# Attention maxima and scores on four 32-column parts of TensorE's array, with TensorE's attention loop written out

## What was changed

Each maximum and each score is multiplied as four products on 32 columns of the array (a score of the last tile, with 65 rows, as three), and only the last of them raises the semaphore. TensorE's loop over the blocks of queries is written out, so its addresses and wait counts are constants. The other engines keep their loops.

```diff
+    COLS = 32
...
                 bank, ago = bank_of(n)
                 mx_free.next()
-                if mx_free.turn is not None or mx_free.n > ago:
+                if mx_free.n > ago:
                     pe.wait_ge(s_mx, mx_free.now() - ago)
...
-                ins = pe.matmul(ps[:, bank, 0:MC], Qs[0:MAXROW, bass.ds(q0, P)], ks[0:MAXROW, h, m0:m0 + MC],
-                                start=True, stop=True)
+                for c0 in range(0, P, COLS):
+                    ins = pe.matmul(ps[c0:c0 + COLS, bank, 0:MC], Qs[0:MAXROW, q0 + c0:q0 + c0 + COLS],
+                                    ks[0:MAXROW, h, m0:m0 + MC], start=True, stop=True, tile_position=(0, c0))
                 ins.then_inc(s_mxmm, 1)
...
-                pe.matmul(ps[0:r, SCB + bank, :], ks[0:ROWS, h, kt * P:kt * P + r],
-                          Qs[0:ROWS, bass.ds((qb & 1) * (H * 512) + h * 512, 512)],
-                          start=True, stop=True).then_inc(s_sc, 1)
+                q0 = (qb & 1) * (H * 512) + h * 512
+                for c0 in range(0, r, COLS):
+                    c1 = min(c0 + COLS, r)
+                    ins = pe.matmul(ps[c0:c1, SCB + bank, :], ks[0:ROWS, h, kt * P + c0:kt * P + c1],
+                                    Qs[0:ROWS, q0:q0 + 512], start=True, stop=True, tile_position=(0, c0))
+                ins.then_inc(s_sc, 1)
...
-                unit(0, 0, 0, nxt=(0, 1), first=True)
-                with pe.Fori(0, QB - 1) as it:
...
-                    unit(1, it, 1, nxt=(it, 2), prep=it + 1)
-                    unit(2, it, 2, nxt=(it, 3))
-                    unit(3, it, 3, nxt=(it + 1, 0))
-                    unit(4, it + 1, 0, nxt=(it + 1, 1), post=True)
-                    turns.close()
-                unit(1, QB - 1, 1, nxt=(QB - 1, 2))
-                unit(2, QB - 1, 2, nxt=(QB - 1, 3))
-                unit(3, QB - 1, 3)
-                weigh(G - 1, KT - 1, (KT * 4 - 1) % 2)
+                for u in range(G * QB):
+                    qb, g = u // G, u % G
+                    unit(u, qb, g, nxt=((u + 1) // G, (u + 1) % G) if u + 1 < G * QB else None, first=(u == 0),
+                         prep=qb + 1 if g == 1 and qb < QB - 1 else None, post=(g == 0 and qb > 0))
+                weigh(G - 1, KT - 1, (KT * G * QB - 1) % 2)
```

More of the change, by code:

```diff
@@ L649, in project_q @@
                 for kc in range(NC):
-                    ins = pe.matmul(ps[:, bank, :], wq[:, kc, c * P:(c + 1) * P], xT[:, kc, bass.ds(qb * 512, 512)],
+                    ins = pe.matmul(ps[:, bank, :], wq[:, kc, c * P:(c + 1) * P], xT[:, kc, qb * 512:(qb + 1) * 512],
                                     start=(kc == 0), stop=(kc == NC - 1))
@@ L689, in score @@
                 sc_free.next()
-                if sc_free.turn is not None or sc_free.n > ago:
+                if sc_free.n > ago:
                     pe.wait_ge(s_exp, sc_free.now() - ago)
-                pe.matmul(ps[0:r, SCB + bank, :], ks[0:ROWS, h, kt * P:kt * P + r],
-                          Qs[0:ROWS, bass.ds((qb & 1) * (H * 512) + h * 512, 512)],
-                          start=True, stop=True).then_inc(s_sc, 1)
+                q0 = (qb & 1) * (H * 512) + h * 512
[4 more added lines that the diff above has]
+                ins.then_inc(s_sc, 1)
             exp_seen = Count()
@@ L827, in attention @@
                 pe.wait_ge(s_kstack[1], 96 * (layer + 1))
-                unit(0, 0, 0, nxt=(0, 1), first=True)
-                with pe.Fori(0, QB - 1) as it:
-                    turns = Turns(it, QB - 1, [
-                        (norm_seen, 4), (qt_seen, NC), (xa_seen, 2), (mrow_seen, 16), (oTc_seen, 2), (mx_free, 256),
-                        (mp_seen, 4 * NR), (sc_free, 52 * 4), (exp_seen, 52 * 4), (osb_seen, 4), (osbT_seen, 4), (stack_seen, 96)])
-                    unit(1, it, 1, nxt=(it, 2), prep=it + 1)
-                    unit(2, it, 2, nxt=(it, 3))
-                    unit(3, it, 3, nxt=(it + 1, 0))
-                    unit(4, it + 1, 0, nxt=(it + 1, 1), post=True)
-                    turns.close()
-                unit(1, QB - 1, 1, nxt=(QB - 1, 2))
-                unit(2, QB - 1, 2, nxt=(QB - 1, 3))
-                unit(3, QB - 1, 3)
-                weigh(G - 1, KT - 1, (KT * 4 - 1) % 2)
+                for u in range(G * QB):
[3 more added lines that the diff above has]
+                weigh(G - 1, KT - 1, (KT * G * QB - 1) % 2)
                 if layer == 0:
```

## What the kernel has to compute

```python
q = (query @ Wq + bq).reshape(B, Nq, NUM_HEADS, HEAD_DIM).transpose(0, 2, 1, 3)
k = (key @ Wk + bk).reshape(B, Nk, NUM_HEADS, HEAD_DIM).transpose(0, 2, 1, 3)
v = (value @ Wv + bv).reshape(B, Nk, NUM_HEADS, HEAD_DIM).transpose(0, 2, 1, 3)
attn = jax.nn.softmax(jnp.einsum('bhqd,bhkd->bhqk', q, k) * SCALE, axis=-1)
out = jnp.einsum('bhqk,bhkd->bhqd', attn, v)
return out.transpose(0, 2, 1, 3).reshape(B, Nq, QUERY_DIM) @ Wo + bo
```

## Where the time went without the edit

| | |
|---|---|
| median of 3 runs | 1919.62 us |
| span of the profiled execution | 1921.9 us |
| time of the profiled execution | 1921.13 us |
| TensorE products busy | 1738.1 us (90%), 9388 instructions |
| TensorE weight loads busy | 728.3 us (38%), 9388 instructions |
| VectorE busy | 1295.1 us (67%) |
| ScalarE busy | 1098.1 us (57%) |
| VectorE maxima (L1274) | 2048, 1047.3 us busy, 0.51 us each |
| scores (L692), maxima (L667), value sums (L708) | 1664, 2048, 3328 instructions |

### One profiled run, no edit

One profiled execution on the slowest core, in us unless ns is written; L12 is line 12 of the kernel. 1 busy time (PEld: TensorE's weight loads), 2 busy tenths in 40 slices (PEclk: granted clock), 3 DMA queues, 4 the chain that ended last, 5 costly groups with the idle time before them and its releaser, 6 DMA issues.

```text
span 1921.9 us, 32629 instructions
## 1 busy us (share of the span) xinstructions
PE 1738.1 (90%) x9388; PEld 728.3 (38%) x9388; DVE 1295.1 (67%) x2879; ACT 1098.1 (57%) x2058; POOL 246.9 (13%) x641
## 2 busy tenths in 40 slices
PE   6599999999999999846999999999999995399997
PEld 4323333333333332423333333333333323266765
DVE  5388886888688885435888868887888844612211
ACT  4147775777677777412477767776777782022221
POOL 3031000100010000100310001001000000124332
PEclk8579998999999999966799989999999997599999
DMA  8900300300030000373012003000300005025341
GB/s 181 138 1 17 34 2 3 50 2 1 3 50 1 1 1 1 61 108 49 1 27 24 2 3 51 2 1 19 34 2 2 1 1 197 22 66 128 75 126 22
DMA packets 52880, 72.58 MB, mean 38 GB/s; under 512 B 4106, under 2 KB 44689, under 8 KB 52562
## 3 DMA queue, kind: packets, MB, share of 16 engines
q1 hardware_dynamic: 46552, 61.90, 17.0%
q0 software_dynamic: 6144, 8.39, 2.5%
HBM read 50.62 MB, written 19.66 MB: 37 GB/s over the span
## 4 chain that ended last, share of the span: by engine, by line
PE 85%; DMA 6%; DVE 3%; ACT 3%; issue 2%; POOL 1%; SPq 1%; ACTq 0%; POOLq 0%; DVEq 0%
PE ps L708 22%; PE ps L667 22%; PE ps L692 20%; PE ps L970 6%; PE ps L989 6%; PE ps L678 2%; PE ps L733 2%; PE ps L650 2%; DMA query_stack<-q_parts_scratch 1%; DMA w_out<-in_L_xattn_Wo_dram 1%; DMA k_parts_scratch<-key_stack 1%; DMA q_parts_scratch<-parts 1%; ACT probs_or_tokens L1075 1%; PE ps L619 1%; PE ps L718 1%
## 5 line engine op out<-in xcount | busy, mean ns | idle before, releaser
L1274 DVE TENSOR_REDUCE max_of_chunks<-ps 128x1 f32<-128x401 f32 x2048 | 1047.3, 568 | 261.9 <-PE ps L667 251.2
L1075 ACT ACTIVATE probs_or_tokens<-ps 128x512 f32<-128x512 f32 (+1 forms) x1664 | 881.2, 598 | 327.3 <-PE ps L692 315.9
L667 PE MATMUL ps<-key_stack,query_stack 96*128 96x401 bf16 x2048 | 679.5, 353 | 31.4 <-DMA query_stack<-q_parts_scratch 30.0
L692 PE MATMUL ps<-query_stack,key_stack 99*128 (+2 forms) x1664 | 616.7, 386 | 24.2 <-issue 11.0
L708 PE MATMUL ps<-probs_or_tokens,values_and_ones 128*32 128x512 f32 (+1 forms) x3328 | 452.9, 612 | 2.7 <-ACT probs_or_tokens L1075 1.4
L667 PEld LDWEIGHTS ps<-key_stack,query_stack 96*128 (+1 forms) x2048 | 199.6, 99 | 552.2 <-DVE max_of_chunks L1274 308.4
L692 PEld LDWEIGHTS ps<-query_stack,key_stack 99*128 99x128 bf16 (+1 forms) x1664 | 164.4, 100 | 207.3 <-ACT probs_or_tokens L1075 50.8
L515 POOL TENSOR_TENSOR max_parts<-zero_column,max_work 128x4 bf16<-128x4 f32 (+1 forms) x96 | 19.9, 208 | 1041.7 <-DVE max_work L1279 1041.7
L970 PE MATMUL ps<-query_stack,key_stack 128*128 128x512 f32 x256 | 115.8, 607 | 0.7 <-ACT query_stack L1185 0.7
L989 PE MATMUL ps<-key_stack 128*128 128x256 f32 x512 | 113.5, 380 | 0.0
L708 PEld LDWEIGHTS ps<-probs_or_tokens,values_and_ones 128*32 128x32 f32 (+1 forms) x3328 | 66.1, 108 | 122.2 <-issue 67.3
(11 more groups left out here) (164 smaller groups left out, 907.5 us busy)
## 6 DMA issues: line engine op xcount, KB each, us to landing
key_stack<-in_L_ffn_W_dram SPq DMA_DIRECT2D x16, 1024.0 KB, 9.6
query_stack<-q_parts_scratch SPq DMA_DIRECT2D x48, 256.0 KB, 9.4
key_stack<-k_parts_scratch SPq DMA_DIRECT2D x24, 400.2 KB, 13.6
q_parts_scratch<-parts SPq DMA_DIRECT2D x24, 256.0 KB, 2.4
k_parts_scratch<-key_stack SPq DMA_DIRECT2D x4, 1200.8 KB, 10.4
x_resident<-in_x_dram SPq DMA_DIRECT2D x1, 2048.0 KB, 10.6
normed_tokens_scratch<-probs_or_tokens SPq DMA_DIRECT2D x4, 512.0 KB, 9.3
out_dram<-x_resident SPq DMA_DIRECT2D x1, 2048.0 KB, 11.8
```

The costliest lines, as they stand in the source:

```text
L667: ins = pe.matmul(ps[:, bank, 0:MC], Qs[0:MAXROW, bass.ds(q0, P)], ks[0:MAXROW, h, m0:m0 + MC], start=True, stop=True)
L692: pe.matmul(ps[0:r, SCB + bank, :], ks[0:ROWS, h, kt * P:kt * P + r], Qs[0:ROWS, bass.ds((qb & 1) * (H * 512) + h * 512, 512)], start=True ...
L1075: act.activation(probs[0:r, par, j, :], ps[0:r, SCB + bank_of(4 * kt + j)[0], :], ACT.Exp, scale=SCALE).then_inc(s_exp, 1)
L1274: dve.tensor_reduce(mpart[:, r, (n - first) // 4, n % 4:n % 4 + 1], ps[:, bank_of(n)[0], 0:MC], AX.X, ALU.max).then_inc(s_mx, 1)
```

## Measured

New time over old: 0.9678, so faster.

The changed kernel takes 1859.79 us (median of 4 runs, 1851.3 to 1862.58) against 1920.38 us. The ratio is 0.9678, 95% interval 0.9653 to 0.9703: 3.2% faster. The profiled execution took 1851.3 us, the fastest of the four, and its span is 1849.4 us.

A forecast was written before the change was run, and what follows sets the result against it. TensorE was taken to set the time in both attention stages. From 1920 us, minus 79 for shape changes, minus 16 for loop turns, plus 25 given back to VectorE: 1850 us, 8 times in 10 between 1795 and 1945.

The forecast's parts named there:

- A step shrinks by 0.19 us: Attention step: going into and out of the value sums' array shape costs 0.09 + 0.10 us, 79 us over 416 steps.
- Four narrow products run side by side in the time of one: TensorE, maxima and scores: 11,000 more pairs of weight load and product, four narrow ones taking the wide one's time.
- The rival, that TensorE cannot be fed that densely: TensorE, maxima and scores: 0.27 us per fourfold product makes the kernel slower, 2075 us; chance of slower 0.23.
- 16 us at the turns of the loop: TensorE's loop turns: 3 us lost, then partly lower clock; four places at 4 us save 16 us.
- VectorE takes 25 us back: VectorE's maxima need 2.5 us of a step shrinking to 2.64 us; with three banks to rotate, 25 us is given back.

## Review

### Why the prediction held, and which terms were off

The forecast was 1850 us (1795 to 1945), faster with a chance of 0.73. Measured were 1859.79 us, and the profiled execution took 1851.3.

**The main cause is the end of TensorE's changes of shape.** Before, the value sums ran on four 32-column parts of the array and all around them on 128 columns. With the loop written out but the wide products kept, the kernel took 1904.56 us; with the narrow products besides, 1859.79. So 45 of the 60 us come from the shape and 15 from TensorE's loop. That it is the change of shape and not the narrow product itself was shown by the kernel with narrow maxima and wide scores: it has 92 changes of shape a unit instead of 2, and took 2098.85 us. Each one costs about 0.1 us (maximum to score 0.28 us with it, 0.17 without). The Trainium skill, TensorEngine Tiling (Array Packing), section Key Properties, says that a change of tiling mode drains the engine while a change of tile does not. The trace agrees in that only the change of shape costs time: 0.28 against 0.17 us.

**A step shrinks by 0.19 us: right.** The forecast read two gaps around a value sum from single starts, 0.09 and 0.10 us, as the price of going into its shape and out of it, 79 us in 416 steps. They shrank by 0.08 and 0.12 us (0.27 to 0.19 and 1.00 to 0.88), the step from 2.84 to 2.64 us and the ordinary unit of 13 steps from 39.26 to 36.75 us. Of these 2.51 us, 2.38 are the shape (39.13 us with the loop written out alone).

**Four narrow products run side by side in the time of one: right.** They take 0.17 us for a maximum and 0.22 for a score. The rival, that TensorE cannot be fed that densely, with 2075 us, did not happen in the steady state: in a step of 2.64 us TensorE gets through some 44 products and their weight loads. (Of the two times from which the rival was priced, 0.32 us for four transposes with a change of shape stands in the rows shown; the 0.22 us without does not.)

**16 us at the turns of the loop: right in size.** 15 us were measured, of them 11 at the turns themselves. Part of the stall at a turn is left: VectorE, whose own loop turns there, stands 3.0 us and TensorE waits 2.1 us for it. With the loops of all engines written out the kernel took 1837.39 us.

**VectorE takes 25 us back: this step failed.** The forecast expected maxima to wait for PSUM banks that VectorE had not yet read, as VectorE would be busy 2.5 of a step of 2.64 us. It took nothing measurable back in ordinary units, which gained the full 2.51 us for 13 steps. Even so the shape did not bring its 79 us: between the first and the last finished sums of the two layers the narrow products saved 47.6 us in the profiled executions, where 30 units at 2.38 us would be 71.4. That the sum nearly held is luck: two terms that the forecast did not have took back 24 us, in place of the 25 us that VectorE did not take. The first, 12.5 us in the profiled execution, is new stalls, shown: the longer stream of TensorE's instructions stands still up to 3.7 us while six loads of the query stack are queued. Starting those loads one by one in the later blocks took the kernel to 1841.79 us. As this is 18 us less, and the 12.5 us are of the fastest of the changed kernel's four executions, the stalls may have cost more in the others, which have no trace. The second is that other wide products now pay for the changes of shape. The transposes of the finished sums start 0.32 us after a score and hold the next score back for 0.59 us, against 0.22 and 0.44 with everything around them wide:

```profile
235.03 0.39 PE L698 MATMUL ps<-query_stack,key_stack 99*32 99x512 bf16 x4
235.35 0.66 PE L724 MATMUL ps<-identity,attn_T 128*128 128x128 f32 x4
235.94 0.40 PE L698 MATMUL ps<-query_stack,key_stack 99*32 99x512 bf16 x4
```

```profile
242.51 0.38 PE L694 MATMUL ps<-query_stack,key_stack 99*128 99x512 bf16 x1
242.73 0.60 PE L720 MATMUL ps<-identity,attn_T 128*128 128x128 f32 x4
243.17 0.38 PE L694 MATMUL ps<-query_stack,key_stack 99*128 99x512 bf16 x1
```

(the changed kernel, then the one with the loop written out alone; start us, duration us). The twelve units that also project queries or results gained 0.7 to 2.5 us against the kernel with the loop written out, 1.4 on the mean, where ordinary ones gained 2.4: 11.3 us less in all. They have more wide products, as these four products of the query projection show, in the same order:

```profile
165.87 0.34 PE L670 MATMUL ps<-key_stack,query_stack 96*32 96x401 bf16 x4
166.14 1.98 PE L652 MATMUL ps<-x_normed_T,w_query 128*128 128x512 f32 x4
168.06 0.40 PE L698 MATMUL ps<-query_stack,key_stack 99*32 99x512 bf16 x4
```

```profile
169.79 0.33 PE L669 MATMUL ps<-key_stack,query_stack 96*128 96x401 bf16 x1
169.96 1.88 PE L652 MATMUL ps<-x_normed_T,w_query 128*128 128x512 f32 x4
171.68 0.38 PE L694 MATMUL ps<-query_stack,key_stack 99*128 99x512 bf16 x1
```

Into them it takes 0.27 us instead of 0.17 and out of them 1.92 instead of 1.72, 0.30 us more. Such a unit has two of these groups, 0.6 of the 0.9 us that the first one lacks. In the first unit that projects results, the starts around its four groups give 1.1 of 1.3 us. What takes the rest is open.

### What to carry to other kernels

Count how often TensorE's instructions change between the whole array and parts of it, read one change from two starts with and without it, and give neighbours one shape before making any of them narrow alone; making only the maxima narrow cost 179 us here. When instructions are multiplied or a loop is written out, look for gaps put down to issue that begin where the program has no wait, and see whether a bulk transfer is running then. If a fix removes its stall but not the time, compare the lengths of the units it should change: here the same edit helped in later blocks and hurt in the first.

### What the runs showed of the hardware

- A change between 128 columns and 32-column parts costs about 0.1 us (bf16 product to bf16 product 0.28 against 0.17 us, and 0.32 against 0.22).
- Four narrow bf16 products of 401 columns, each with its own weight load, go through in 0.17 us, where the wide one took 0.18.
- Loads that fill the DMA engines (116 GB/s) can hold TensorE still for 3.7 us without any wait in the program. One load in flight at a time removed it, and with 18,776 TensorE instructions in place of 40,792 it did not come.
- A turn of VectorE's loop cost it 3.0 us of issue, and the array waited 2.1 of them.
